# Two layers of a fused network without a meeting of the engines between them

### Which function is being tuned?

```python
def recurrent_tail(x, y, g):           # layer 1, behind the scan
    y = group_norm(y) * gn_w + gn_b
    x = x + y * g @ Wo.T
    xc = ln(x)
    sxc = shift(xc) - xc
    rr = sigmoid((xc + sxc * fmaa_r) @ fWr.T)
    kk = square(relu((xc + sxc * fmaa_k) @ fWk.T))
    return x + rr * (kk @ fWv.T)

def grouped_query(x, ctx, mask):       # layer 2: 32 heads of 8, 8 of keys and values
    q, k, v = x @ Wq + bq, ctx @ Wk + bk, ctx @ Wv + bv
    attn = softmax(q @ k.T / sqrt(8) + mask)
    return ln(attn @ v @ Wo + bo + x) * gamma + beta

def wide(h, ctx):                      # layer 3, twice
    k, v = ctx @ wk + bk, ctx @ wv + bv       # the "units" of the kernel
    return softmax((h @ wq + bq) @ append(k, bias_k).T / sqrt(128)) @ append(v, bias_v) @ wo + bo
```

### What was edited?

The meeting between the recurrent and the grouped-query layer is taken away. Slots -13 to -6, with their sixteen fills, are issued inside the tail of the last batch; so are the queries and keys of batch 1 and the clearing of the padded values. Seven of the last batch's late units stand around these slots, four ahead of them; their copies go through four buffers instead of two, and from the fifth on through other banks. The loads of the transposed mask and of the next value weights are issued from inside the batch. Units 64 to 127 go with slots -1 to 62. Semaphores that two stages now share are renamed or split, which the cut diff leaves out mostly.

```diff
+        ahead_out = [ahead_pair[:, 0, :], ahead_pair[:, 1, :], KT[:, :, :].rearrange("p k n -> p (k n)"),
+                     V[:, :, :].rearrange("p t n -> p (t n)")]
...
+        EACH = [12, 12, 12, 20]
+        UNIT0 = [FIRST + sum(EACH[:b]) for b in range(B)]
+        IN_SCAN = DIM1 - 1
+        LATE0 = UNIT0[B - 1] + 1 + IN_SCAN
+        LATE = EACH[B - 1] - 1 - IN_SCAN
+
+        def room_of(u):
+
+            return u % 2 if u < LATE0 else (u - LATE0 + 2) % 4
+
+        def stores_before(u, room):
+            return 16 * sum(room_of(v) == room for v in range(u))
+
...
-            if u >= 2:
-                act.wait_ge(ahead_stored[u % 2], 16 * (u // 2))
+            if stores_before(u, room_of(u)):
+                act.wait_ge(ahead_stored[room_of(u)], stores_before(u, room_of(u)))
             if h is None:
-                act.activation(ahead_out[:, u % 2, :], bank_[:, :], ACT.Copy).then_inc(ahead_copied, 1)
+                act.activation(ahead_out[room_of(u)], bank_[:, :], ACT.Copy).then_inc(ahead_copied, 1)
             else:
-                act.activation(ahead_out[:, u % 2, :], bank_[:, :], ACT.Identity,
+                act.activation(ahead_out[room_of(u)], bank_[:, :], ACT.Identity,
...
-            for sem_ in ahead_stored:
-                sp.wait_ge(sem_, 16 * UNITS // 2 * (2 - a))
+            for room, landed in enumerate(ahead_stored):
+                sp.wait_ge(landed, stores_before(UNITS * (2 - a), room))
...
             sp.wait_ge(key_parts_kept, 16 * PARTS * (b + 1))
             sp.dma_start(k_rows[b % 2][0:72, :, :],
                          key_parts_dram[b].rearrange("a c (d h) n -> (a c d) h n", d=DIM2)).then_inc(key_rows_landed, 16)
-            sp.wait_ge(query_parts_kept, 16 * PARTS * 2 * (b + 1))
             for s in range(2):
+                sp.wait_ge(query_parts_kept[s], 16 * PARTS * (b + 1))
                 sp.dma_start(q_rows[b % 2][0:72, s, :, :],
                              query_parts_dram[b, s].rearrange("a c (d h) n -> (a c d) h n", d=DIM2))\
-                    .then_inc(query_rows_landed, 16)
-
-
-
...
-        FIRST_UNIT = -4
+        FIRST_UNIT = -1
+        IN_TAIL = -5
...
-            for at in range(-LEAD2, LAST):
+            for at in range(IN_TAIL, LAST):
                 n, i = at // CHUNKS2, at % CHUNKS2
                 b = n // 2
                 if i == 0 and n % 2 == 0 and n >= 0 and b + 1 < B:
                     if b > 0:
                         sp.wait_ge(st_done, 4 * b * CHUNKS2)
...
+                def second_batch():
+                    flip_x2(1)
+                    keys_of(1)
+                    queries_of(1)
+
...
-                for i in (0, 1):
-                    ins = pool.memset(v_pad[i], 0.0)
-                ins.then_inc(pad_cleared, 1)
-                pool.wait_ge(pad_cleared, 1)
-                for i in (0, 1):
-                    for j in (0, 1):
-                        ins = pool.memset(v_pad[i][:, :, :, j, 16 + 8 * j:24 + 8 * j], 1.0)
-                ins.then_inc(pad_ready, 1)
-                for at in range(-LEAD2, LAST):
+                for at in range(IN_TAIL, LAST):
...
+            def late_bank(n):
+                return (S0, S1)[n % 2] if n < 4 else (J1, O1)[n % 2]
...
                 main(B - 1, B - 2, 2, 0)
-                meet(eng, name)
...
                         pe.wait_ge(loaded["w2"], 16 * 5)
+                        slot, _, second_batch = slots2["pe"](pe)
                         keys2_pe(pe, J1, 0)
                         pe.wait_ge(ahead_copied, u0 + 1 + IN_SCAN)
                         queries2_pe(pe, J0)
-                        ahead_late(1)
+                        for n in range(1, 4):
+                            ahead_late(n)
                         pe.wait_ge(yg_ready, 1)
                         flip_out()
-                        ahead_late(2)
+                        pe.wait_ge(keys2_ready, 1)
+                        ahead_late(4)
                         project_out(2)
-                        ahead_late(3)
-                        ahead_late(4)
+                        second_batch()
                         flip_xc(2)
-                        for n in range(5, 9):
-                            ahead_late(n)
+                        pe.wait_ge(ahead_copied, LATE0 + 4)
+                        slot(-13)
+                        slot(-12)
                         project_fk(2)
                         project_fr(2)
-                        ahead_late(9)
+                        ahead_late(5)
+                        slot(-11)
                         project_fv(2)
-                        ahead_late(10)
+                        ahead_late(6)
+                        slot(-10)
+                        for n in range(7, 11):
+                            ahead_late(n)
+                            slot(n - 16)
                         ahead_late(11)
                     else:
                         for n in range(1, EACH[b] - 1 - IN_SCAN):
...
                         root_of_tail(2)
+                        clear_values2(pool)
+                        split_keys2(pool, 2)
+                        split_queries2(pool, 2)
                         finish_tail(b, 2)
...
                     if following == 2:
+                        slot, _ = slots2["dve"](dve)
                         add_out(b, 2)
                         normalise_xc(b, 2)
+                        slot(-13)
                         mix_channels(2)
+                        for at in range(-12, IN_TAIL):
+                            slot(at)
 
...
                     for b in range(B):
                         for n in range(EACH[b]):
-                            if b == B - 1 and n == 1 + IN_SCAN + 2:
+                            late_n = n - 1 - IN_SCAN if b == B - 1 else None
+                            if late_n == 1:
                                 sp.wait_ge(ones_ready, 2)
                                 keep_key_parts(sp, 0, 1)
+                            if late_n == 2:
                                 keep_query_parts(sp, 0, 1)
                                 spread_rows(sp, 0)
+                            if late_n == 5:
+                                sp.wait_ge(y_done, 4)
+                                load(mask2T, "mask2T", "mask2T", d["mask2T"].rearrange("(t p) s -> p t s", p=P))
+                                keep_key_parts(sp, 1, 2)
+                                keep_query_parts(sp, 1, 2)
+                            if late_n == LATE - 1:
+                                sp.wait_ge(ahead_done, UNITS)
+                                load_ahead("v")
                             store_ahead(sp, UNIT0[b] + n)
-                        lead(sp, 1)
-                    load(mask2T, "mask2T", "mask2T", d["mask2T"].rearrange("(t p) s -> p t s", p=P))
-                    load_ahead("v")
+                        if b < B - 1:
+                            lead(sp, 1)
                 elif i == 2:
                     stacked_sp(sp, load_wide, load_ahead)
                     lead(sp, 1)
```

More of the change, by code:

```diff
@@ L218, in build @@
         loaded = {n: sem(f"loaded_{n}") for n in
-                  ("ident", "const", "x_first", "x", "ctx_first", "ctx",
-                   "mask0", "ctxT", "cols", "quarter", "rows", "w0", "w0_vo", "w1", "w2", "mask2T", "wide0", "wide1", "ahead", "ahead_k1", "ahead_v0", "ahead_k0", "fc")}
+                  ("ctxT", "cols", "rows", "w1", "w2", "mask2T", "wide0", "wide1", "ahead", "ahead_k1", "ahead_v0", "ahead_k0", "fc")}
         arrived = sem("arrived")
@@ L398, in front_act @@
         def front_act(layer, act, b, bank_x, bank_a):
+            turn = 2 if layer == 3 else 1
             if layer is None:
@@ L415, in front_act @@
                 ins.then_inc(hT_ready, 1)
[L416 to L421, removed]
         T = S + 1
-        qk_done, q_ready, v_ready = step("qk_done"), step("q_ready"), step("v_ready")
-        logits_done = step("logits_done")
+        qk_done, q_ready = step("qk_done"), step("q_ready")
         def project_head(pe, a, g, h):
@@ L496, in build @@
         zeros0_ready = names0("zeros0_ready")
+        loaded.update({n: names0(f"loaded_{n}") for n in
+                       ("ident", "const", "x_first", "x", "ctx_first", "ctx", "mask0", "quarter", "w0", "w0_vo")})
+        halves_ready, mask_ready, w2_cleared, gate_ready = (names0(n) for n in ("halves_ready", "mask_ready", "w2_cleared",
+                                                                                "gate_ready"))
         def rows0(region):
@@ L1188, in queries2_act @@
             if b > 0:
-                act.wait_ge(query_parts_kept, 16 * PARTS * 2 * b)
+                for half in query_parts_kept:
+                    act.wait_ge(half, 16 * PARTS * b)
             for dst in (q_exact, q_parts[0]):
@@ L1321, in stacked_sp @@
                     sp.wait_ge(key_rows_landed, 16 * B)
-                    sp.wait_ge(query_rows_landed, 16 * 2 * B)
```

(129 more changed lines are left out.)

142 lines of the change are left out of this document (56 added, 86 removed).

### What does the profiler show before the change?

The page is one execution under the profiler, slowest core; times in us unless marked ns, Lnnn a source line. Parts: engine busy times, 40 slices in busy tenths (PEclk is TensorE's granted clock), DMA queues, the critical chain, the costliest instruction groups (busy, mean ns, idle before and its releaser), DMA issues.

```text
span 1270.0 us, 17682 instructions
## 1 busy us (share of the span) xinstructions
PE 1194.1 (94%) x5936; PEld 840.6 (66%) x5936; DVE 792.3 (62%) x2357; ACT 535.7 (42%) x1233; POOL 215.5 (17%) x430
## 2 busy tenths in 40 slices
PE   5989899999996889999997999999999999999998
PEld 4566554655553434444434888888888888888887
DVE  4646377867773567877855666666656666666520
ACT  2355533544443245554553434343443434343332
POOL 3240152434251201020111100000000000000000
PEclk9899999999998799999999999999999999999999
DMA  7669031111115355335247412121203030500000
GB/s 223 177 166 268 11 123 75 42 59 50 51 59 166 135 160 187 124 121 172 86 142 256 158 57 77 52 82 46 87 16 119 9 126 4 196 1 2 1 9 25
DMA packets 95033, 124.42 MB, mean 98 GB/s; under 512 B 7264, under 2 KB 72960, under 8 KB 92704
## 3 DMA queue, kind: packets, MB, share of 16 engines
q1 hardware_dynamic: 94320, 123.00, 30.1%
q10 hardware_dynamic: 624, 0.30, 0.1%
HBM read 79.33 MB, written 43.65 MB: 97 GB/s over the span
## 4 chain that ended last, share of the span: by engine, by line
PE 81%; DMA 5%; DVE 4%; ACT 3%; POOL 2%; issue 2%; SPq 2%; ACTq 1%; POOLq 0%; DVEq 0%
PE TT L2486 9%; PE J L2478 9%; PE J L2498 9%; PE S L2452 4%; PE TT L2462 4%; PE OO L1102 4%; PE OO L2452 4%; PE OO L1105 4%; PE J L324 2%; PE J L1371 2%; PE OO L2719 2%; PE J L1105 2%; PE S L1341 2%; PE S L324 2%; PE J L333 1%
## 5 line engine op out<-in xcount | busy, mean ns | idle before, releaser
L2556 ACT ACTIVATE PT<-TT 128x512 f32<-128x512 f32 x128 | 76.4, 597 | 283.0 <-PE TT L2462 283.0
L2591 POOL COPY On<-probs 128x8 f32<-128x8 f32 x128 | 29.0, 227 | 471.5 <-DVE probs L2626 442.3
L2637 DVE TENSOR_SCALAR QK<-J,cols 128x256 f32<-128x256 f32 x126 | 61.0, 484 | 69.8 <-PE J L2478 69.8
L2626 DVE TENSOR_SCALAR probs<-probs,inv 128x257 f32<-128x257 f32 x256 | 79.1, 352 | 4.5
L2462 PE MATMUL TT<-ident,probs 128*128 128x128 f32 x512 | 76.9, 273 | 2.6 <-DVE probs L2626 2.6
L2462 PEld LDWEIGHTS TT<-ident,probs 128*128 128x128 f32 x512 | 64.0, 141 | 16.3 <-DVE probs L2626 3.4
L2632 DVE COPY km<-TT 128x256 f32<-128x256 f32 x128 | 54.2, 423 | 31.0 <-PE TT L2486 30.7
L1105 PE MATMUL OO<-ctxT,weights_a 128*128 128x512 f32 x136 | 66.4, 610 | 6.1 <-SPq L308 3.5
L1102 PE MATMUL OO<-weights_a,ctxT 128*128 128x512 f32 x136 | 66.0, 607 | 6.5 <-ACT weights_a L1116 3.3
L2345 DVE TENSOR_TENSOR_SCAN early<-km,early 128x256 f32<-128x256 f32 x64 | 64.3, 1045 | 10.9 <-ACT early L2116 10.1
L2486 PE MATMUL TT<-PT,weights_a 128*128 128x256 f32 x256 | 66.6, 383 | 0.0
(11 more groups left out here) (416 smaller groups left out, 2636.4 us busy)
## 6 DMA issues: line engine op xcount, KB each, us to landing
wide_keys<-weights_a SPq DMA_DIRECT2D x64, 256.0 KB, 2.1
wide_values<-weights_a SPq DMA_DIRECT2D x56, 256.0 KB, 2.0
weights_a<-wide_keys SPq DMA_DIRECT2D x16, 512.0 KB, 7.2
weights_a<-wide_values SPq DMA_DIRECT2D x16, 512.0 KB, 8.4
early<-wide_keys SPq DMA_DIRECT2D x16, 512.0 KB, 8.0
early<-wide_values SPq DMA_DIRECT2D x16, 512.0 KB, 9.1
query_parts<-weights_a SPq DMA_DIRECT2D x32, 192.0 KB, 2.8
weights_a<-in_L_xattn_wv SPq DMA_DIRECT2D x2, 2048.0 KB, 9.9
```

The costliest lines, as they stand in the source:

```text
L2556: act.activation(PT[:, n % 2, :], T0[:, :], ACT.Copy).then_inc(pt3_ready, 1)
L2626: ins = dve.tensor_scalar(P_[n % 2][:, qt, :], P_[n % 2][:, qt, :], inv[:, qt, n % 32:n % 32 + 1], None, ALU.mult)
```

### How fast was the old version?

| what | value |
|---|---|
| median of 3 runs | 1268.82 us (1265.31 to 1270.81) |
| profiled execution, own time | 1271.81 us |
| profiled execution, span | 1270.0 us |
| TensorE busy (PE) | 1194.1 us, 94% |
| VectorE busy (DVE) | 792.3 us, 62% |
| ScalarE busy (ACT) | 535.7 us, 42% |
| GpSimd busy (POOL) | 215.5 us, 17% |
| chain that ended last | PE 81%, DMA 5%, DVE 4%, ACT 3% |

### What did the forecast say?

The prediction took TensorE, busy 94% of the span, as the bound. 18 us won at slot 0, less 5.5 for three units, plus 2 for four rooms, gave about 15 us: 1254 us, 1.2% less, between 1242 and 1265.

### Faster or slower?

Change in run time: -0.45%.

The changed kernel takes 1262.05 us (median of 9 runs, 1259.61 to 1265.15) against 1267.38 us before (9 runs): a ratio of 0.9955, 95% interval 0.9939 to 0.9971. It is faster, by 0.45% where 1.2% was forecast; the time lies inside the forecast range of 1242 to 1265, and the size of the gain is under half of the forecast. The profiled execution took 1260.73 us, its span is 1258.9 us; TensorE is busy 1188.2 us of it (1194.1 before).

The account below looks back on a forecast made before the run.

Parts of the forecast that it names:

- 18 us won at slot 0: Between the recurrent and grouped-query layers: slot 0 starts at about 436 instead of 453.87, 18 us won.
- 5.5 lost to three units: Three units moved out of the lead-in come back later, partly in the last slots, at 1.83 us each: 5.5 us.
- 2 saved by four buffers: Four rooms for late stores, in place of two, save some 2 us of store waits.
- slot 0 at about 436: Start of the grouped-query layer's slot 0 after the change, instead of 453.87.
- 46 us of work: TensorE's work after the change, at full clock, in the 74 us from 380 to slot 0: about 46 us.
- some 5 us of idle time ahead of the first fills: In the last batch's tail TensorE still idles some 5 us, as the first fills need query rows back from memory.
- the maxima's way through GpSimd, ScalarE and a store: Stays ahead of slot 0, together with ten fills that take 7 us of VectorE; no separate size given.
- little but fills: From 422.54 to 453.87, behind the meeting, TensorE runs little but fills, waiting for VectorE's maxima at clock 0.50 and 0.63.
- The meeting and the fills: Between the layers: the meeting, 1.73 us, is taken away and sixteen fills go into the recurrent chain.
- The first fills: In the last batch's tail: they wait for the query rows back from memory, put at about 404.
- The strongest way to the other side: Kept keys' loads start some 10 us later, fills delay VectorE 5 us, clock stays low: about 1277 us; slower by over 0.5%: 0.05.

### Why was the prediction wrong in its size?

The forecast was about 15 us, from 18 us won at slot 0 (the first slot of the grouped-query layer that uses the maxima), 5.5 lost to three units that move behind it, and 2 saved by four buffers. The direction held; the size did not: 5.33 us by the medians, 0.45% (the forecast had given 0.12 to a change within 0.5%).

**The main cause.** The forecast put slot 0 at about 436, with 46 us of work for TensorE from 380 on, some 5 us of idle time ahead of the first fills and about 5 us left for all idle time behind them (436 - 380 - 46 - 5). It named "the maxima's way through GpSimd, ScalarE and a store" as what stays ahead of slot 0, but gave that way no wait behind other transfers. That step failed. In the changed kernel TensorE idled 4.06 us between the matmul of batch 0's keys and the first fill, near the forecast, and 11.97 us from there to slot 0. The longest piece is a wait of 4.68 us for the last hop of the maxima, a transfer of 24 KB. Before, it left 5.5 us ahead of the loads of batch 1's rows (its queries and keys, split and stored ahead), and three units ran over it. After, it leaves behind 2 MB of value weights and 1.44 MB of rows and took 11.81 us from issue to use; slot 0 won 9.74 us instead of 18.

With the rows' loads issued once the maxima had landed, the kernel took 1256.51 us (0.9907 of the time before). With the value weights cut to a sixteenth as well (the later units then compute from what lies in the buffer), the maxima landed within 2.87 us, slot 0 had won 15.2 us and the kernel took 1251.56 us (0.9873). That is about the time that was forecast, by other terms: 15.2 us won at slot 0 instead of 18, and 1.0 coming back instead of 5.5 less 2. The Trainium skill, page "DMA: Bandwidth & Descriptors", section "Issuing engines are not separate DMA queues", states that transfers started by different engines run on the same 16 DMA engines and interleave. The traces agree: the transfer on ScalarE's queue took 11.81 us beside both loads on SyncE's queue, 7.97 beside the rows with few weights, at most 4.84 with the rows behind it and at most 2.87 with both out of its way.

**The clock made it dearer.** Behind the idle time the granted clock is 0.54 from 441 to 448, and the unit there takes 3.62 us against 1.88 at full clock, the two levels being 1.2 and 2.4 GHz. With five unused matmul calls in the place of the idle time that unit took 1.88 us and the way from slot 0 to the wide layer was 2.93 us shorter. The Trainium skill, page "TensorE: Matmul & The Clock Gate", section "What's actually happening", says that the low clock is the default and that activity releases it. The traces agree: 3.62 us behind the idle time, 1.88 behind the matmuls. Another part of the low clock is not the wait's: behind the last fills, ahead of the wait, a unit took 3.78 us as well, and holding the rows back left that as it was (3.78 us).

**The three units.** The forecast took 5.5 us back for them, less 2 us of store waits; 3.67 us came back. That these agree is luck: with the clock kept up by busy matmuls, or with the rows' loads late, only 0.7 to 1.2 us come back. And the units gave little at slot 0: moved alone in the kernel before, they left slot 0 within 0.26 us and cost 2.59 us behind it (ratio 1.0023), though the rows' loads then also went off with the maxima. The units had run in time that TensorE spent waiting, and the count of 46 us of work until slot 0 had booked them as work saved. The forecast had read the stretch behind the meeting, from 422.54 to 453.87, as "little but fills"; of the 24.90 us that TensorE is busy there, fills are 11.80 and four units 7.56, and the queries and keys of batch 1 and the values of batch 0 take most of the rest.

**The four buffers** were put at 2 us, from the waits of the kernel before. In the new order a held-up copy stops the copies of batch 1's keys and queries too: with two buffers one copy waited 9.89 us, slot 0 was at 74.46 us from the keys' matmul (64.99 with four, 74.73 before), and the kernel took 1272.23 us, slower than before (1.0044). Without this term the change gains nothing; it was sized at 2 us where two buffers cost 8 to 10.

**The meeting and the fills**, which the forecast counted among what is taken away or moved, are worth little one by one, as in the changed kernel the maxima's transfer ends last anyway: with a meeting put back behind the fills the kernel took 1260.54 us (0.9943), with the sixteen fills run behind the late units 1262.08 us (0.9944), both as fast as the change (0.9955) within the intervals.

**What else was said.** The first fills were put at about 404, 24.9 us behind the keys' matmul; they ran at 396.63, 20.4 us behind it. The strongest way to the other side, the kept keys loaded too late for the wide layer, did not come: their loads started 1.56 us behind the transposes that open the wide layer, where they had started 3.17 us ahead of them, and TensorE shows no wait for them.

What stays open: with few value weights and the rows' loads left early, the runs were some 6 us faster than the trace explains between the keys' matmul and the wide layer. Whether fills in the tail gain something once the maxima's transfer is out of the way wasn't tried, nor were batch 1's keys and queries taken out of the tail, nor the four buffers put alone into the kernel before.

### What carries over to other kernels?

When a change draws work together, list what every queue has in flight at the moment of the smallest transfer that the next step waits for, and let the large loads go behind it: 24 KB behind 3.4 MB cost a wait of 4.68 us here, a meeting put back one of 1.46. Price a wait with the clock behind it: 4.7 us idle cost another 2.5 to 2.9 us. Before counting work that is moved as work saved, ask whether it ran in time that was waited through anyway. And before reading a difference of a microsecond or two between traces, look for the same instructions at another clock.

### What was not expected of the hardware?

The 24 KB transfer took at most 2.87 us with little beside it, and 11.81 us beside 3.4 MB whose loads had begun on another engine's queue 3.0 to 4.2 us earlier. With five unused matmul calls of 512 columns in place of 4.68 us of idle time, the unit behind them ran in 1.88 us instead of 3.62. And behind one and the same wait of 2.02 us, in the recurrent layer's tail, behind the same work, the granted clock fell in four of seven traces of the changed kernel and its variants and stayed up in three (two and two of those taken on one chip); the first fill came 1.7 us later where it fell.
